# Graph attention, two layers on one core: the mean row in a fixed slot of every list of gathered rows, and powers, sums and stores at other places in the order

## The diff under test

The mean row leaves the table. Slot 0 of each of the three gather buffers holds it for all lists (`place_mean`), and a penalty hides it where a row has neighbours; TensorE sums it into all 128 partitions rather than one. So each list is one slot wider in the scores, weights and sums than it has gathers, and a row without neighbours no longer needs a gather. Five distinct lists get one or two slots fewer. Layer 1's gathers wait only for the 16 stores of rows; the loads for tile 0 wait for the row of scores. Of the last mean, 14 of 16 groups are summed ahead, where it was 15, and at an earlier place. Three powers move inside the next list, behind its fixed gathers; the stores of rows move one step later; and VectorE takes counts and row copies ahead of scores within a step.

```diff
-MEAN_ROW = WIDE
 KEYS = WIDE + 1
+LAST_ROW = WIDE - 1
...
-ROOM = (30, 30, 24)
+ROOM = (31, 31, 25)
...
+    @property
+    def width(self):
+        return self.slots + 1
...
-UNITS = (Unit(1, 3, 30, 2, 11, 14, 16, 16), Unit(4, 4, 26, 2, 15, 18, 20, 20), Unit(8, 4, 22, 2, 18, 21, 23, 23),
+UNITS = (Unit(1, 3, 30, 2, 11, 14, 16, 16), Unit(4, 4, 25, 2, 15, 18, 20, 20), Unit(8, 4, 22, 2, 18, 21, 23, 23),
          Unit(12, 4, 24, 2, 21, 24, 26, 26), Unit(16, 4, 20, 2, 25, 28, 30, 30), Unit(20, 4, 20, 2, 29, 32, 34, 34),
-         Unit(24, 4, 18, 1, 32, 35, 37, 37), Unit(28, 4, 16, 1, 37, 39, 40, 40), Unit(32, 8, 24, 1, 44, 46, 47, 48),
-         Unit(40, 8, 22, 1, 52, 54, 55, 56), Unit(48, 4, 18, 1, 55, 57, 58, 58), Unit(52, 4, 16, 1, 59, 61, 62, 62),
+         Unit(24, 4, 18, 1, 32, 35, 37, 37), Unit(28, 4, 16, 1, 37, 39, 40, 40), Unit(32, 8, 22, 1, 44, 46, 47, 48),
+         Unit(40, 8, 20, 1, 52, 54, 55, 56), Unit(48, 4, 18, 1, 55, 57, 58, 58), Unit(52, 4, 16, 1, 59, 61, 62, 62),
          Unit(56, 4, 16, 1, 63, 65, 66, 66), Unit(60, 4, 12, 1, 67, 68, 69, 70))
...
 STAGES = ((1, 0, 23, 25, 28), (2, 0, 26, 28, 31), (3, 0, 29, 31, 34), (4, 0, 33, 35, 38), (5, 0, 37, 39, 41), (6, 0, 40, 42, 44),
-          (7, 0, 42, 45, 47), (0, 0, 48, 49, 51), (8, 0, 50, 51, 53), (8, 1, 51, 54, 56), (9, 0, 58, 59, 61), (9, 1, 59, 61, 63),
+          (7, 0, 42, 45, 47), (0, 0, 48, 49, 51), (8, 0, 50, 51, 54), (8, 1, 51, 54, 56), (9, 0, 58, 59, 61), (9, 1, 59, 61, 63),
           (10, 0, 60, 63, 65), (11, 0, 64, 65, 67), (12, 0, 70, 71, 73), (13, 0, 72, 73, 75))
...
-POW_AFTER = {4: (1,), 5: (2,), 6: (3,), 7: (4, 5, 6), 8: (7, 0), 9: (8,), 11: (9,), 12: (10,), 13: (11, 12, 13)}
+POW_IN = {8: (6,), 9: (0,), 10: (8,)}
+POW_AFTER = {4: (1,), 5: (2,), 6: (3,), 7: (4, 5), 8: (7,), 11: (9,), 12: (10,), 13: (11, 12, 13)}
...
-LAYER_1 = ((8, 9, 24, 12), (4, 6, 30, 16), (6, 8, 26, 14), (9, 10, 22, 12), (10, 12, 22, 12), (12, 14, 20, 10),
-           (2, 3, 22, 12), (1, 2, 26, 14), (0, 1, 30, 16), (3, 4, 24, 12))
+LAYER_1 = ((8, 9, 22, 12), (4, 6, 30, 16), (6, 8, 26, 14), (9, 10, 20, 12), (10, 12, 20, 12), (12, 14, 18, 10),
+           (2, 3, 22, 12), (1, 2, 25, 14), (0, 1, 30, 16), (3, 4, 24, 12))
...
-        count = max(4 if j == len(JOBS) - 1 else 2, -(-job.slots // most))
-        size = -(-job.slots // count)
-        out += [(h, n, s, min(s + size, job.slots)) for s in range(0, job.slots, size)]
+        count = max(4 if j == len(JOBS) - 1 else 2, -(-job.width // most))
+        size = -(-job.width // count)
+        out += [(h, n, s, min(s + size, job.width)) for s in range(0, job.width, size)]
...
-TABLE_0 = 16 * 6
-TABLE_1 = TABLE_0 + 16 * (QUADS + 2)
+TABLE_0 = 16 * 4
+TABLE_1 = TABLE_0 + 16 * QUADS
...
-        over_n = sb("over_n", [P, 1])
+        over_n = sb("over_n", [P, P])
...
-                sp.wait_ge(table_stored, TABLE_0)
+                sp.wait_ge(scores_stored, 16)
...
-            def store_mean(l):
-                sp.wait_ge(mean_ready, l + 1)
-                sp.dma_start(tabs[l][MEAN_ROW:MEAN_ROW + 1, :], mean_wh[:, :]).then_inc(table_stored, 16)
-                sp.dma_start(scores_row[l].rearrange("(t p) -> t p", p=P), scores_t).then_inc(table_stored, 16)
+            def store_scores(l):
+                sp.wait_ge(scores_copied, l + 1)
+                sp.dma_start(scores_row[l].rearrange("(t p) -> t p", p=P), scores_t).then_inc(scores_stored, 16)
...
-                    if (t, part) == (tail.copied + 2, 1):
+                    if (t, part) == (tail.copied + 3, 1):
                         store_rows(n)
             for n, tail in enumerate(TAILS):
-                if (tail.copied + 2) * PARTS + 1 - PARTS >= STREAM - RING:
+                if (tail.copied + 3) * PARTS + 1 - PARTS >= STREAM - RING:
                     store_rows(n)
-            store_mean(1)
+            store_scores(1)
...
-            sp.wait_ge(table_stored, TABLE_1)
+            sp.wait_ge(scores_stored, 32)
...
-                        out=G[b][:, k * ROW:(k + 1) * ROW], out_offset=None, in_=tabs[JOBS[j].layer],
+                        out=G[b][:, (k + 1) * ROW:(k + 2) * ROW], out_offset=None, in_=tabs[JOBS[j].layer],
                         in_offset=bass.IndirectOffsetOnAxis(ap=idx[b][:, k:k + 1], axis=0),
-                        bounds_check=MEAN_ROW, oob_is_err=False).then_inc(gathered[b], 16)
+                        bounds_check=LAST_ROW, oob_is_err=False).then_inc(gathered[b], 16)
                 pool.reg_add(landing[b], landing[b], 16 * (last - first))
+
+            def power_of(n):
+                u = POWERS[n]
+                t0, tiles = (0, G4) if u == 0 else (UNITS[u].first, UNITS[u].n)
+                pool.wait_ge(spread_ready, 1 + max(i for i, tail in enumerate(TAILS) if tail.unit == u))
+                pool.tensor_tensor(rstd[:, t0:t0 + tiles], var[:, t0:t0 + tiles], power[:, 0:tiles], ALU.pow).then_inc(powered, 1)
...
+                for u in POW_IN.get(j, ()):
+                    power_of(POWERS.index(u))
...
-                act.activation(e[j % 2][:, 0:job.n * job.slots], e[j % 2][:, 0:job.n * job.slots], ACT.Exp).then_inc(exped, 1)
+                act.activation(e[j % 2][:, 0:job.n * job.width], e[j % 2][:, 0:job.n * job.width], ACT.Exp).then_inc(exped, 1)
...
-                    done = pe.matmul(psA[0:1, 0:G4 * ROW], over_n[:, :], wh[:, cols(q * G4, ROW, G4)],
+                    done = pe.matmul(psA[:, 0:G4 * ROW], over_n[:, :], wh[:, cols(q * G4, ROW, G4)],
...
-                                     start=(k == 0), stop=(k == job.slots - 1))
+                                     start=(k == 0), stop=(k == job.width - 1))
...
-                if (t, part) == (TAILS[-2].copied, 0):
+                if (t, part) == (TAILS[-3].copied, 3):
                     pe.wait_ge(dense_taken, PIECES)
                     pe.wait_ge(counted, ONES + 2)
-                    pe.wait_ge(rows_ready, QUADS - 1)
-                    add_means(1, 0, QUADS - 1)
+                    pe.wait_ge(rows_ready, QUADS - 2)
+                    add_means(1, 0, QUADS - 2)
             pe.wait_ge(rows_ready, QUADS)
-            add_means(1, QUADS - 1, QUADS)
+            add_means(1, QUADS - 2, QUADS)
...
-            def finish_table(l):
+            def place_mean(l):
+                dve.wait_ge(mean_summed, l + 1)
+                if l == 0:
+                    dve.wait_ge(zeroed, BUFFERS)
+                for b in range(BUFFERS):
+                    done = dve.tensor_reduce(G[b][:, 0:ROW], psA[:, 0:G4 * ROW].rearrange("p (k c) -> p c k", c=ROW), AX.X, ALU.add)
+                done.then_inc(mean_ready, 1)
+
+            def copy_scores(l):
                 dve.wait_ge(scores_turned, l + 1)
                 if l:
-                    dve.wait_ge(table_stored, TABLE_0)
-                dve.tensor_copy(scores_t, psD[0:TILES, 0:P])
-                dve.drain()
-                dve.wait_ge(mean_summed, l + 1)
-                dve.tensor_reduce(mean_wh[:, :], psA[0:1, 0:G4 * ROW].rearrange("p (k c) -> p c k", c=ROW), AX.X, ALU.add)\
-                    .then_inc(mean_ready, 1)
+                    dve.wait_ge(scores_stored, 16)
+                dve.tensor_copy(scores_t, psD[0:TILES, 0:P]).then_inc(scores_copied, 1)
...
-                dve.tensor_scalar(pens[b][:, 0:n * s], z[:, 0:n * s], 1.0, NEG, ALU.add, ALU.mult)
+                penalties = by_tile(pens[b][:, 0:n * (s + 1)], n)
+                dve.tensor_scalar(penalties[:, :, 1:s + 1], by_tile(z[:, 0:n * s], n), 1.0, NEG, ALU.add, ALU.mult)
+                dve.tensor_copy(penalties[:, :, 0:1], no_mean[:, job.first:job.first + n].rearrange("p (c a) -> p c a", a=1))
...
-                dve.scalar_tensor_tensor(key[0][:, 2 * w:2 * w + n], degree[:, 0:n], 0.0, mean_key[:, unit.first:unit.first + n],
-                                         ALU.is_equal, ALU.mult)
-                dve.tensor_scalar(entries[:, 0:n], degree[:, 0:n], 1.0, None, ALU.max)
-                dve.drain()
-                dve.tensor_reduce(length[u % 2][:, :], entries[:, 0:n], AX.X, ALU.add)
+                dve.tensor_scalar(no_mean[:, unit.first:unit.last + 1], degree[:, 0:n], 0.0, NEG, ALU.is_gt, ALU.mult)
+                dve.tensor_reduce(length[u % 2][:, :], degree[:, 0:n], AX.X, ALU.add)
+                dve.drain()
                 top = kept[:, KEPT[u]:KEPT[u] + 8 * -(-unit.slots // 8)]
-                pick(u, top, key[0][:, 0:2 * w + n], key[1][:, 0:2 * w + n], unit.slots)
+                pick(u, top, key[0][:, 0:2 * w], key[1][:, 0:2 * w], unit.slots)
...
-                n, s = job.n, job.slots
+                n, s = job.n, job.width
...
-                    finish_table(0)
+                    place_mean(0)
+                    copy_scores(0)
                 if t - 3 in DENSE_AT:
                     dense_copy(DENSE_AT.index(t - 3))
                 if t - 5 in DENSE_AT:
                 for u, unit in enumerate(UNITS):
                     if unit.last == t - 2:
                         count(u)
```

(40 more changed lines are left out.)

## The computation

```python
def gat(h, adj, W, a):                 # both layers; W or W.T
    Wh = h @ W
    e = leaky_relu((Wh @ a1)[:, None] + (Wh @ a2)[None, :], 0.2)
    scores = where(adj > 0, e, -9e15)  # a row with no neighbour: softmax is 1/N everywhere
    return elu(softmax(scores, axis=1) @ Wh)

h = maximum(layernorm(x), 0); x = x + gat(h, adj, W0, a0)
h = maximum(layernorm(x), 0); x = x + gat(h, adj, W1, a1)
```

## Where the time went without the edit

| | |
|---|---|
| time, median of 3 | 1153.02 us (1152.99 to 1153.3) |
| the profiled execution's own time | 1149.62 us |
| its span in the profile | 1147.8 us |
| PE busy | 769.9 us (67%) |
| DVE busy | 648.1 us (56%) |
| ACT busy | 566.8 us (49%) |
| POOL busy | 545.6 us (48%) |
| mean granted TensorE clock | 0.805 |
| chain that ended last | DMA 37%, PE 22%, DVE 11%, issue 9%, ACT 9%, POOL 8% |

### Profiler output for the unedited kernel

The page is one execution under the profiler, slowest core; times in us unless marked ns, Lnnn a source line. Parts: engine busy times, 40 slices in busy tenths (PEclk is TensorE's granted clock), DMA queues, the critical chain, the costliest instruction groups (busy, mean ns, idle before and its releaser), DMA issues.

```text
span 1147.8 us, 13064 instructions
## 1 busy us (share of the span) xinstructions
PE 769.9 (67%) x3652; PEld 536.8 (47%) x3652; DVE 648.1 (56%) x1889; ACT 566.8 (49%) x422; POOL 545.6 (48%) x503
## 2 busy tenths in 40 slices
PE   3656666867797776586785777646054976668684
PEld 2422223645674454262562455423053855566573
DVE  7341553867676454642555466564175776776735
ACT  5667677867877777877748768500001001110100
POOL 9107646155265330034026324440777777657770
PEclk9995656969797889797889798867577977888797
DMA  9999999999999999999979999510811101111110
GB/s 321 304 245 404 402 404 401 417 402 410 412 404 410 410 406 415 412 350 405 414 305 387 397 415 412 214 17 11 308 19 16 25 15 25 22 23 24 20 22 9
DMA packets 89616, 299.32 MB, mean 261 GB/s; under 512 B 48138, under 2 KB 50342, under 8 KB 57284
## 3 DMA queue, kind: packets, MB, share of 16 engines
q1 hardware_dynamic: 74532, 289.65, 65.8%
q0 software_dynamic: 14368, 8.74, 4.0%
q10 hardware_dynamic: 640, 0.07, 0.1%
HBM read 298.35 MB, written 6.51 MB: 266 GB/s over the span
## 4 chain that ended last, share of the span: by engine, by line
DMA 37%; PE 22%; DVE 11%; issue 9%; ACT 9%; POOL 8%; DVEq 2%; POOLq 1%; SPq 1%; ACTq 0%
DMA arena<-in_adj 36%; PE psS L810 15%; ACT arena L559 8%; POOL G L497 8%; PE psC L747 4%; DVE arena L1097 4%; PE psA L781 1%; PE psW L774 1%; SPq L379 1%; DVE arena L1170 0%; DVE arena L1172 0%; DVE code L967 0%; DVE room L1120 0%; POOLq L516 0%; DVE at_code L969 0%
## 5 line engine op out<-in xcount | busy, mean ns | idle before, releaser
L497 POOL DMA_INDIRECT G<-table,idx x449 | 496.9, 1107 | 367.3 <-issue 236.7
L559 ACT ACTIVATE arena<-arena,minus_half 128x2048 bf16<-128x2048 int32 x252 | 501.4, 1999 | 157.7 <-DMA arena<-in_adj 146.3
L747 PE MATMUL psC<-arena,planes 128*128 128x342 bf16 x1512 | 324.1, 367 | 161.7 <-ACT arena L559 159.6
L810 PE MATMUL psS<-arena,ident 128*128 128x256 f32 (+1 forms) x1440 | 348.2, 405 | 72.0 <-DVE arena L1097 72.0
L810 PEld LDWEIGHTS psS<-arena,ident 128*128 128x128 f32 x1440 | 293.8, 208 | 122.5 <-issue 68.3
L747 PEld LDWEIGHTS psC<-arena,planes 128*128 128x128 bf16 x1512 | 156.2, 112 | 313.2 <-ACT arena L559 168.2
L1097 DVE TENSOR_TENSOR arena<-G,e 128x704 f32<-128x704 f32 (+7 forms) x268 | 209.9, 850 | 42.8 <-PE psS L810 42.8
L967 DVE MAX8 code<-psC 128x8 f32<-128x342 f32 x63 | 32.8, 520 | 262.6 <-PE psC L747 262.6
L578 ACT ACTIVATE e<-e 128x64 f32<-128x64 f32 (+12 forms) x24 | 7.0, 292 | 247.9 <-DVE e L1082 247.9
L525 POOL TENSOR_TENSOR rstd<-var,power 128x4 f32<-128x4 f32 (+1 forms) x14 | 16.7, 1194 | 205.7 <-DVE var L1146 175.9
L800 PE MATMUL psA<-ident,length 128*1 128x128 f32 x48 | 12.8, 365 | 108.6 <-DVE idx L1005 70.3
(11 more groups left out here) (154 smaller groups left out, 574.7 us busy)
## 6 DMA issues: line engine op xcount, KB each, us to landing
arena<-in_adj SPq DMA_DIRECT2D x252, 1024.0 KB, 13.8
G<-table,idx POOLq DMA_INDIRECT x449
acc<-in_adj SPq DMA_DIRECT2D x8, 512.0 KB, 14.9
acc<-scores SPq DMA_DIRECT2D x8, 512.0 KB, 15.9
arena<-in_adj SPq DMA_DIRECT2D x8, 512.0 KB, 11.4
arena<-scores SPq DMA_DIRECT2D x8, 512.0 KB, 12.2
table<-wh SPq DMA_DIRECT2D x4, 528.0 KB
table<-wh SPq DMA_DIRECT2D x16, 132.0 KB
```

The lines of the kernel that those rows point to most:

```text
L497: pool.indirect_dma_start(out=G[b][:, k * ROW:(k + 1) * ROW], out_offset=None, in_=tabs[JOBS[j].layer], in_offset=bass.IndirectOffsetOnAxi ...
L559: act.activation(signs[n % SIGNS][:, 0:PART], ring[n % RING].bitcast(I32), ACT.Sign, bias=minus_half[:, :])\
L747: done = pe.matmul(psC[c][:, 0:WIDTH], planes[part * PER_PART + k], signs[n % SIGNS][:, k * WIDTH:(k + 1) * WIDTH], start=(part == 0 and k ...
L810: done = pe.matmul(psS[h][:, 0:n * F], ident[:, :], prod[nth % 2][:, (k - lo) * n * F:(k - lo + 1) * n * F], start=(k == 0), stop=(k == jo ...
```

## Forecast, written ahead of the run

Bound up to about 735 us by the adjacency stream at roughly 405 GB/s, then by one serial chain: last tails, mean, stores, layer 1's gathers. 12 + 3 + 4 - 2 = 17 us gained, so 1136 us, range 1124 to 1146.

## Measured

Faster: a run takes 1.1% less time than it did.

The kernel takes 1140.71 us (median, 1139.59 to 1143.79) beside 1153.16 us for the kernel before: ratio 0.9893, 95% interval 0.9872 to 0.9914, 12.4 us faster. The profiled execution took 1140.47 us, its span is 1138.6 us, the mean granted clock 0.807.

A forecast was written before the change was run, and what follows sets the result against it.

The forecast's parts named there:

- The 12 us at the joint: Between last power and layer 1's first gather: gathers need only the last rows, start near 792.5 us, gaining 12 us.
- The terms of 0.5 us and of 2 to 3 us: At the joint, after the change: about 0.5 us to copy the last rows, some 2 to 3 us to store them.
- Shorter lists, 3 us: Layer 1's gathers: one or two fewer in the first list, one fewer in the seventh or eighth, gaining 3 us.
- Moves under the stream, 4 us: Adjacency stream's dips in four slices: moved powers and row stores recover a third of 13 us, so 4 us.
- Wider lists, 2 us of cost: Lists summed one slot wider, cancelled in the wide stretch by fewer slots; extra DVE chunks and small copies cost perhaps 2 us.

The follow-up runs named there:

- fixed slot alone: Changed kernel with the order under the stream, the place of layer 1's mean sum and the waits of layer 1's gathers all as before: 1145.84 us, ratio 0.9959.

## Review

### Why the prediction was right, and which terms were off

**The outcome.** The prediction was 1136 us, faster, in a range from 1124 to 1146 us; measured were 1140.71 us, 12.4 us below the kernel before. Direction and range held; the forecast gain of 17 us was 4.6 us too large.

**The main cause** is the joint between the two layers: the sum of layer 1's mean no longer stands in TensorE's queue ahead of the last tail's transposes and product, and the gathers no longer wait for the mean row and the stored scores. With both undone, and the old order under the stream on both sides, the first gather of layer 1 comes at 801.30 instead of 795.06 us, the span is 1141.5 instead of 1135.4 us, and the ratio to the kernel before is 0.9959 instead of 0.9870. That is 6 us by the traces and some 10 us by the ratios, which were measured on two chips; measured together, the changed kernel took 1140.68 us and the fixed slot alone 1145.84 us. The profiled executions, one of each kernel (us):

| kernel | last power starts | first gather of layer 1 | power to gather | gather to end of span |
|---|---|---|---|---|
| before | 787.76 | 804.39 | 16.6 | 343.4 |
| changed | 788.85 | 795.15 | 6.3 | 343.5 |
| changed, traced again | 790.82 | 797.15 | 6.3 | 343.4 |
| mean sum at its old place | 787.40 | 802.00 | 14.6 | 341.7 |
| waits put back | 789.05 | 798.15 | 9.1 | 341.4 |
| old order under the stream | 788.86 | 795.06 | 6.2 | 340.3 |
| most of the mean sum left out | 785.75 | 792.10 | 6.4 | 342.6 |
| fixed slot alone | 784.96 | 801.30 | 16.3 | 340.2 |

The column from power to gather separates the two parts of the joint. The sum's old place costs 8.3 us of it, the waits 2.8 us, and the waits only 1.7 us where the sum is at its old place too. In the time of the whole kernel the place put back alone gave 0.9928, beside 0.9893 and 0.9908 of the changed kernel, and the waits put back alone 0.9903, no difference; what hides a part of both is the last column, on which the last section says more.

From before to after, the whole 9.2 us between the two traces are there at the first gather: 3.1 us with the fixed slot alone, 6.2 us with the joint, nothing with the moves under the stream. The joint, predicted at 12 us, thus gave half of that in the traces, and the slot's lead was in no term of the prediction. That the total came out within 5 us is in part luck.

**The 12 us at the joint** were predicted from the last power, 9.34 us of mean matmuls and 1.78 us of a store. The first gather did start 9.2 us earlier. The step that was wrong is what the matmuls held up. The prediction had the last rows copied 0.5 us after the power, and only the mean and its store late. In the trace before, the transposes and product of those very rows waited for the matmuls, and the copy came at 799.13 us. Dropping the wait alone would have gained little: with the sum put back and no wait, the gather was at 802.00 us. After, the copy starts 2.4 us behind the power's start (788.85 to 791.28 us), and 3.4 us pass from its end to the gather (791.71 to 795.15 us). The terms of 0.5 us and of 2 to 3 us were too small.

**A cost that the prediction did not have:** the sum's new place is ahead of the last list's sum. The last list was scored 2.2 us earlier than before, yet the last power started 1.1 us later. With 12 of the 14 groups left out the last list's sum started at 772.91 instead of 777.88 us, the power and the gather 3.1 us earlier, and the ratio was 0.9878. So the sum, 8.5 us long, was moved from a place where it cost most of its length to one where it costs 3 us. It delays the last list's sum by 5.0 us there, but that sum then finds the granted clock at 1.00 and takes 5.78 us; with most of the mean left out the clock rose only after 776 us and it took 7.65 us.

**Shorter lists, 3 us:** in the traces this term was nothing. Layer 1 has 7 gathers fewer, 206 beside 213, at 1.3 us each. GpSimd's waits before gathers in layer 1 were, before:

```profile
POOL G L497 <- DVE arena L1097: 13.6, 2, 8.9
```

and after (us in total, times, longest):

```profile
POOL G L502 <- DVE arena L1106: 22.6, 3, 10.8
```

The wait for VectorE's weighing grew by 9.0 us, and 7 gathers at 1.3 us are 9.1 us. All 7 were dropped in the lists ahead of the last stretch, where the wide lists' weights and sums set the pace. In the last stretch, where gathers bind, both kernels have 73 gathers and take 103.4 and 103.3 us (1015.84 to 1119.28, 1005.61 to 1108.93).

**Moves under the stream, 4 us:** this gain did not come. With powers, stores, counts and row copies in their old order the kernel took 0.9870 of the time before, and the changed kernel 0.9893 and 0.9908, so with the moves it is 3 to 4 us slower. Against 405 GB/s the four slices lose 12.8 us before, 10.3 us after, and 9.5 us with the moves undone, so what the stream gained is not theirs. But the traces don't show that the moves cost time either. With the old order the last part is signed at 726.32 instead of 728.93 us and the last list of layer 0 is scored at 767.93 instead of 769.28 us; that lead ends at the mean sum, behind which the last list's sum starts at 777.89 and 777.88 us, and the first gather comes at 795.06 and 795.15 us. The 3.2 us between the two spans arise behind it, 3.0 us of them in three lists of layer 1 whose code is the same and whose clock rose later in the changed kernel (last section). Whether the moves have a part in that was not tested.

**Where the stream's lead comes from** is not settled. Before and after, the tenth part is signed at 58.03 and 55.33 us, and that lead of 2.7 us is there with the slot alone too (55.24 us). The fixed slot removes a table of keys, whose 64 fills took 1.87 us (1.38 and 0.49) ahead of most of VectorE's work in the kernel before:

```profile
1.64 1.38 DVE L924 MEMSET mean_key<- 128x1 f32 x48
3.41 0.49 DVE L924 MEMSET mean_key<- 128x1 f32 x16 [0.39 <-issue]
```

That the fills are the cause was not tried, and the traces speak against it for the larger part. The changed kernel traced again has no such fills either, and its tenth part is signed at 56.73 us, a lead of 1.3 us; its fourth is signed at 27.63 us, as before (27.72), and at 26.23 us in the first trace. So 1.4 us of the 2.7 us come and go in one and the same kernel. Another 1.2 us build up from the fifth to the tenth part, which follow one another every 5.24 us before and every 5.00 us in all traces with the slot. TensorE's work for one such part is shorter by that difference: from the start of the packing to the start of the last product it takes 2.91 us before and 2.67 us after. The one instruction that the change touches in it is the sum of layer 0's mean, with 128 columns of weights instead of one; that it is the cause was not tried.

With the fixed slot alone the ratio was 0.9959, so the slot gives some 5 us in all. In the traces it gives 6.3 us of span, of which 3.1 us are there at the first gather and 3.2 us come behind it, where the clock rose earlier.

**Wider lists, 2 us of cost:** their price is seen list by list, but no run separates it from the shorter lists. Together the two terms were to gain 1 us; from the first gather to the end both kernels took 343.4 to 343.5 us. The 30-slot list took 29.02 us instead of 28.04 us; the one that went from 26 to 27 slots falls into six chunks instead of four, and from its scores to the next list's 40.7 us pass instead of 37.6 us; lists with two slots less gave that back (35.5 to 31.8 us, 32.9 to 30.9 us). The last list's sum, 28 matmuls of 8.85 us instead of 24 of 7.83 us, is part of the 1.2 us lost between the last gather and the end.

### What to carry to other kernels

When a long batch of matmuls stands near the end of a stage, ask what is behind it in TensorE's queue, and not only who needs its result: here 9.3 us of sums that nobody needed yet delayed two transposes and a small product that everything waited for. Moving it pays by the difference between the two places, so price the new place as well. An instruction taken from an engine that then waits for another engine gains nothing; look at which wait grows. And compare two traces at a few fixed points, here the last power and the first gather, before a small difference in the total is put down to an edit: here 3 us arose where the code was the same.

### What the runs showed of the hardware

The granted clock made a difference of 1.6 us in one list between kernels whose code there is the same. Ahead of the sum of the 27-slot list TensorE had idled 8 us, run two small matmuls and idled 2 us more; the granted clock had fallen to 0.50 at 910 us. In the changed kernel (columns: stretch, its length, PE busy, PEld busy, DVE, ACT, POOL, granted clock, DMA share, GB/s) the clock stays at the lower of its levels, 1.2 GHz of 2.4 GHz, for some 6 us after the sum starts at 917.70 us:

```profile
917.50:920.00 2.50, 2.31 (x6) 1.89 (x7) 2.50 (x5) 0.00 (x0) 1.96 (x2) 0.50 0.19 33
920.00:922.00 2.00, 2.00 (x6) 1.64 (x5) 0.22 (x1) 0.00 (x0) 1.63 (x2) 0.50 0.21 34
922.00:924.00 2.00, 2.00 (x6) 1.55 (x6) 0.00 (x0) 0.00 (x0) 1.42 (x2) 0.53 0.09 16
924.00:926.00 2.00, 2.00 (x11) 1.75 (x10) 1.09 (x2) 0.00 (x0) 1.66 (x2) 1.00 0.15 26
```

With the order under the stream undone the sum starts at 917.24 us, and the clock is up some 3 us later:

```profile
917.00:919.00 2.00, 1.76 (x4) 1.52 (x5) 2.00 (x4) 0.00 (x0) 1.70 (x2) 0.50 0.21 41
919.00:921.00 2.00, 2.00 (x8) 1.64 (x7) 0.77 (x2) 0.00 (x0) 1.39 (x3) 0.73 0.10 18
921.00:923.00 2.00, 2.00 (x11) 1.77 (x10) 0.20 (x1) 0.00 (x0) 1.70 (x2) 1.00 0.16 32
```

From that list's scores to the next list's it was 40.6 us or more in both traces of the changed kernel and in the one with most of the mean left out, and 39.0 to 39.5 us in the other four with the slot. The clock goes with it: worked out from its mean in stretches of half a microsecond, it rose 5.6 to 6.2 us after the start of the sum in the first three and 2.8 to 3.3 us after it in the four. In the kernel before, whose list has one slot less, it rose 6.1 us after. The next two lists add to it: over the three, the changed kernel took 106.1 us and the one with the old order under the stream 103.1 us, 103.3 us with the waits put back and 103.8 us with the mean sum put back.

So 2 to 3 us of what the moves under the stream seem to cost, of what putting back the waits failed to cost, and of the gain of the fixed slot alone, go with the moment at which the clock rose. Each kernel has one trace only (the changed one two), so whether chance decides that moment, or the shift in time that an edit elsewhere brings, was not settled.

The Trainium skill (TensorE: Matmul & The Clock Gate, "What's actually happening") says that the moment at which the clock rises is not tied to a kernel's own start and so varies, by half a microsecond either way. These traces agree that it varies, but the spread here is wider: from 2.8 to 6.2 us after the start of the same work.
